# Graph attention and convolution over edges: VectorE's parts of the first stage split and reordered, softmax loads and operations regrouped, input copies waited for at their readers

**Trace summary.** The page is one execution under the profiler, slowest core; times in us unless marked ns, Lnnn a source line. Parts: engine busy times, 40 slices in busy tenths (PEclk is TensorE's granted clock), DMA queues, the critical chain, the costliest instruction groups (busy, mean ns, idle before and its releaser), DMA issues. The chain is left out here.

```text
span 2501.1 us, 52479 instructions
## 1 busy us (share of the span) xinstructions
PE 2212.6 (88%) x12620; PEld 1572.0 (63%) x12620; DVE 2032.1 (81%) x6014; ACT 1404.6 (56%) x3163; POOL 1789.6 (72%) x1974
## 2 busy tenths in 40 slices
PE   0899999999999999999993699999959999999993
PEld 0566666666666666666662588888836666666662
DVE  1799997999999999988975688888728888888883
ACT  0666665666666666656651366667624444444442
POOL 2788887788888888877861266666646878888884
PEclk9999998999999999989986799999969999999997
DMA  5566565666666666655671467777646666666661
GB/s 170 171 198 191 185 197 152 181 196 187 197 186 184 188 194 187 189 173 179 182 159 48 127 214 223 228 231 231 209 139 165 174 174 178 182 185 188 190 198 42
DMA packets 277221, 448.54 MB, mean 179 GB/s; under 512 B 92514, under 2 KB 108456, under 8 KB 276946
## 3 DMA queue, kind: packets, MB, share of 16 engines
q1 hardware_dynamic: 199474, 309.42, 41.5%
q0 software_dynamic: 48896, 73.00, 11.8%
q10 hardware_dynamic: 28800, 65.55, 6.9%
HBM read 290.60 MB, written 171.76 MB: 185 GB/s over the span
## 5 line engine op out<-in xcount | busy, mean ns | idle before, releaser
L554 POOL DMA_INDIRECT xg<-in_x,sidx x208 | 220.2, 1059 | 114.2 <-issue 61.9
L1168 POOL DMA_INDIRECT x<-x1d,tidx x200 | 226.0, 1130 | 91.5 <-issue 71.0
L554 POOL DMA_INDIRECT xg<-in_x,didx x208 | 233.8, 1124 | 70.5 <-issue 70.5
L1509 POOL DMA_INDIRECT out_rows<-od,tidx x200 | 223.7, 1119 | 57.0 <-issue 56.7
L1496 POOL DMA_INDIRECT xg<-x,sidx x200 | 209.5, 1047 | 65.0 <-issue 59.8
L620 PE MATMUL banks<-rad,w_sb 64*96 64x512 f32 (+1 forms) x500 | 171.3, 644 | 55.3 <-DVE p_s L836 35.5
L766 ACT ACTIVATE x1n<-xn,shift,r 128x160 f32<-128x160 f32 x400 | 175.1, 511 | 39.0 <-ACT outn L798 32.7
L798 ACT ACTIVATE outn<-un,shift,r 128x160 f32<-128x160 f32 x400 | 174.7, 513 | 6.7 <-POOL shift L594 6.6
L1638 ACT ACTIVATE agg<-banks 128x192 f32<-128x192 f32 x200 | 66.3, 331 | 198.2 <-PE banks L1588 198.1
L697 PE MATMUL banks<-w_sb,Ts 128*128 128x96 f32 x800 | 160.1, 283 | 3.8 <-ACT Tv L781 1.8
L687 PEld LDWEIGHTS banks<-id_sb,x1n 128*128 128x128 f32 (+1 forms) x800 | 92.8, 135 | 105.9 <-issue 105.8
(11 more groups left out here) (237 smaller groups left out, 7135.3 us busy)
## 6 DMA issues: line engine op xcount, KB each, us to landing
ybc<-edge_rows SPq DMA_DIRECT2D x250, 192.0 KB
xn<-in_x SPq DMA_DIRECT2D x100, 320.0 KB, 4.8
x<-x1n ACTq DMA_DIRECT2D x100, 320.0 KB, 4.9
out_rows<-outn ACTq DMA_DIRECT2D x100, 320.0 KB, 2.4
ybc<-edge_rows SPq DMA_DIRECT2D x100, 256.0 KB
dline<-dst_line SPq DMA_DIRECT2D x100, 256.0 KB
self_rows<-selfo SPq DMA_DIRECT2D x50, 384.0 KB
selfo<-self_rows SPq DMA_DIRECT2D x50, 384.0 KB
```

The lines of the kernel that those rows point to most:

```text
L554: pool.indirect_dma_start(out=xg[u][:, side * TG + t, :], out_offset=None, in_=x, in_offset=bass.IndirectOffsetOnAxis(ap=idx[:, t:t + 1], ...
L1168: pool.indirect_dma_start(out=x1, in_=x1d[u][:, t, :], in_offset=None, out_offset=bass.IndirectOffsetOnAxis(ap=tidx[u][:, t:t + 1], axis=0 ...
L1509: pool.indirect_dma_start(out=out, in_=od[u][:, t, :], in_offset=None, out_offset=bass.IndirectOffsetOnAxis(ap=tidx[u][:, t:t + 1], axis=0 ...
```

**Timings so far.**

| what | value |
|---|---|
| median of 3 runs | 2498.77 us (2496.46 to 2502.05) |
| profiled execution, its own time / span | 2502.9 us / 2501.1 us |
| busy in the span: PE, DVE, ACT, POOL | 2212.6, 2032.1, 1404.6, 1789.6 us |
| busy in 800 to 1100 us (first stage): PE, DVE, ACT, POOL | 286.28, 278.39, 201.09, 246.34 us of 300 |
| granted TensorE clock, same stretch | 1.00 of full |
| busy in 1250 to 1400 us (end of the first stage, softmax): PE, DVE | 88.75, 87.68 us of 150 |
| last input copy issued / first load of the first stage issued | 18.18 us / 37.02 us |
| first gather of the first stage issued | 41.15 us |

**Computes.**

```python
s_n, v_n = _equiv_layernorm(s, v, gamma_s, beta_s, gamma_v)
msg_s = (s_n @ Ws_src)[src] + (s_n @ Ws_dst)[dst]
msg_v = (v_n . Wv_src)[src] + (v_n . Wv_dst)[dst]
m1_s, m1_v = _cg_tp(msg_s, msg_v, y0, y1, *split(rbf @ W_rbf))
a = sum(leaky((m1_s @ W_alpha).reshape(e, H, AS_)) * alpha_dot)
ex = exp(a - segment_max(a, dst)[dst]); alpha = ex / segment_sum(ex, dst)[dst]
val_s = m1_s @ Ws_val; val_v = (m1_v . Wv_val) * sigmoid(val_s @ Wg)
m2_s, m2_v = _cg_tp(sigmoid(val_s), val_v, y0, y1, w2...)
out = node + project(segment_sum(alpha * values(m2_s, m2_v), dst))
x = _layernorm(x + out)          # then the second layer, likewise
```

**Patch.** VectorE's functions of the first stage are cut into smaller ones, and `period` lists them in another order. The statistics of a node group (`bn_stats`) and their merging (`bn_aggr`) are now apart, with other parts between them; for the second node group the merging of the output statistics (`node_mean_out`, 1) stands in the next half. `norm_start` stands first. The lists of the other engines are as before. In the softmax, four loads of `a_seg` become one, those of `dq_i` are issued by ScalarE, which also converts them, and some VectorE operations are merged. The preamble's copies are waited for in two lots in the first stage.

```diff
     (preamble, SyncE)
-    for a, b in zip((src_idx, dst_idx, dst_cols, dst_next, dst_line, edge_rows, y_edge), given.values()):
-        sp.dma_start(a, b).then_inc(copied, 16)
-    sp.wait_ge(copied, 112)
+    sp.dma_start(src_idx, given["src_idx"]).then_inc(idx_copied, 16)
+    sp.dma_start(dst_idx, given["dst_idx"]).then_inc(idx_copied, 16)
+    sp.dma_start(edge_rows[:, 0:CHUNK], given["edge_rows"][:, 0:CHUNK]).then_inc(idx_copied, 16)
+    for a, b in ((y_edge, "y_edge"), (dst_cols, "dst_cols"), (dst_next, "dst_next"), (dst_line, "dst_line")):
+        sp.dma_start(a, given[b]).then_inc(copied, 16)
+    sp.dma_start(edge_rows[:, CHUNK:cols], given["edge_rows"][:, CHUNK:cols]).then_inc(copied, 16)
     (first stage, SyncE)
-    sp.dma_start(y_all[:], y_edge).then_inc(y_all_in, 16)
+    sp.wait_ge(idx_copied, 48)
     for u in range(2):
         load_idx(0, u)
+    for u in range(2):
         load_rbf(0, u)
...
+    sp.wait_ge(copied, 80)
+    sp.dma_start(y_all[:], y_edge).then_inc(y_all_in, 16)
     halves(sp, ITERS, 3, period)
     (first stage, VectorE: norm_start keeps the sums; centre, radial_features are its rest;
      node_norm -> node_norm, node_mean; node_sum -> node_sum, node_add, node_stats, node_mean_out;
      products -> product_s, product_dot; gated -> gated, gated_product, spread;
      add_outer -> add_outer, sum_outer)
     def period(i, u):
+        at(NORM, norm_start)
         at(CLOSE, add_outer)
-        at(NORM, norm_start)
+        at(NORM, centre)
+        at(CLOSE, sum_outer)
+        at(NORM, radial_features)
+        node(ATTEND, node_mean_out, 1)
         at(ATTEND, attended)
         node(NORM, node_norm, 0)
         at(NORM, norm_squares)
+        node(NORM, node_mean, 0)
         node(MESSAGE, node_sum, 0)
-        at(MESSAGE, products)
+        at(MESSAGE, product_s)
+        node(MESSAGE, node_add, 0)
+        at(MESSAGE, product_dot)
         at(ATTEND, gated)
+        node(MESSAGE, node_stats, 0)
+        at(ATTEND, gated_product)
+        node(MESSAGE, node_mean_out, 0)
+        at(ATTEND, spread)
         at(MESSAGE, product_next)
         at(NORM, norm_end)
         at(MESSAGE, products_left)
         node(MESSAGE, node_sum, 1)
         node(NORM, node_norm, 1)
+        node(MESSAGE, node_add, 1)
+        node(NORM, node_mean, 1)
+        node(MESSAGE, node_stats, 1)
     (softmax)
-    for h in range(HEADS):
-        sp.dma_start(a_seg[h * ITERS:(h + 1) * ITERS, :], a_rows[h]...).then_inc(m_in, 16)
-        sp.dma_start(dq_i[h * ITERS:(h + 1) * ITERS, :], dst_line).then_inc(m_in, 16)
+    sp.dma_start(a_seg[:], a_rows.rearrange("h (q c) -> (h q) c", c=CHUNK)).then_inc(m_in, 16)
     sp.dma_start(hm[:], head_mask).then_inc(m_in, 16)
     (ScalarE)
+    for h in range(HEADS):
+        act.dma_start(dq_i[h * ITERS:(h + 1) * ITERS, :], dst_line).then_inc(m_dq, 16)
+    act.wait_ge(m_dq, 16 * HEADS)
+    nc.scalar.activation(dq[:], dq_i[:], ACT.Copy).then_inc(m_dqf, 1)
     (VectorE)
-    dve.wait_ge(m_in, 16 * (2 * HEADS + 1))
-    v.memset(step[:], -BIG)
-    then(v.tensor_copy(dq[:], dq_i[:]))
-    then(v.tensor_tensor(step[:, 1:CHUNK], dq[:, 1:CHUNK], dq[:, 0:CHUNK - 1], ALU.is_equal))
+    v.memset(step[:, 0:1], -BIG)
+    v.memset(step[:, CHUNK:CHUNK + 1], -BIG)
+    dve.wait_ge(m_dq, 16 * HEADS)
+    then(v.tensor_tensor(step[:, 1:CHUNK], dq_i[:, 1:CHUNK], dq_i[:, 0:CHUNK - 1], ALU.is_equal))
     then(v.tensor_scalar(step[:, 1:CHUNK], step[:, 1:CHUNK], 1.0, BIG, ALU.subtract, ALU.mult))
+    dve.wait_ge(m_in, 32)
...
     for k, c in enumerate((0, CHUNK - 1)):
-        then(v.tensor_scalar(other[:], dq[:], dq[:, c:c + 1], 1.0, ALU.is_equal, ALU.subtract))
-        then(v.tensor_scalar(other[:], other[:], BIG, carry_col[:, k:k + 1], ALU.mult, ALU.add))
-        then(v.tensor_tensor(top_[:], top_[:], other[:], ALU.max))
+        then(v.tensor_scalar(other[:], dq[:], dq[:, c:c + 1], -BIG, ALU.not_equal, ALU.mult))
+        then(v.scalar_tensor_tensor(top_[:], other[:], carry_col[:, k:k + 1], top_[:], ALU.add, ALU.max))
```

More of the change, by code:

```diff
@@ L268, in build @@
         grid_in, line_in, rows_in, placed = sem("grid_in"), sem("line_in"), sem("rows_in"), top_sem("placed")
-        copied, permuted = sem("copied"), sem("permuted")
+        idx_copied, copied, permuted = top_sem("idx_copied"), top_sem("copied"), sem("permuted")
         disorder, total, flag_ok, raw = sem("disorder"), sem("total"), sem("flag_ok"), sem("raw_line")
@@ L290, in _ @@
                     sp.dma_start(grid_next[:], next_grid).then_inc(grid_in, 16)
-                    for a, b in zip((src_idx, dst_idx, dst_cols, dst_next, dst_line, edge_rows, y_edge), given.values()):
-                        sp.dma_start(a, b).then_inc(copied, 16)
-                    sp.wait_ge(copied, 112)
+                    sp.dma_start(src_idx, given["src_idx"]).then_inc(idx_copied, 16)
[3 more added lines that the diff above has]
+                        sp.dma_start(a, given[b]).then_inc(copied, 16)
+                    cols = edge_rows.shape[1]
+                    sp.dma_start(edge_rows[:, CHUNK:cols], given["edge_rows"][:, CHUNK:cols]).then_inc(copied, 16)
                     sp.wait_ge(flag_ok, 1)
@@ L841, in norm_start, with centre @@
                         v.tensor_reduce(sums[u][:], xg[u][:, :, 0:CS], mybir.AxisListType.X, ALU.add).then_inc(s0["sums_ok"], 1)
+                    def centre(i, u):
                         wait_old(dve, s0["zT_vd"], i, u)
@@ L849, in norm_start, with radial_features @@
                         last.then_inc(s0["xc_ok"], 1)
+                    def radial_features(i, u):
                         dve.wait_ge(rbf_in[u], 64 * i + 64)
@@ L859, in norm_squares @@
                         v.tensor_reduce(ssq[u][:, 1, :], sq_v[:], mybir.AxisListType.X, ALU.add).then_inc(s0["ssq_ok"], 1)
-                        dve.wait_ge(s0["ssq_ok"], new(i, u))
                     def norm_end(i, u):
@@ L872, in norm_end, with product_s, product_dot @@
                                         ALU.mult).then_inc(s0["z_ready"], 1)
-                    def products(i, u):
+                    def product_s(i, u):
                         product(i, u, msgs, "msgs_sb", 128, 2, "w_s", p_s, "p_s", "svy_ps")
+                    def product_dot(i, u):
                         product(i, u, msgv, "msgv_sb", 96, 0, "w_vv0", p_vv0, "p_vv0", "av_ps")
@@ L900, in gated, with gated_product @@
                         v.tensor_tensor(valv[u][:], valv[u][:], E(u, 0)[0:96, :], ALU.add).then_inc(s0["valv_sum"], 1)
+                    def gated_product(i, u):
                         dve.wait_ge(s0["valv_sum"], new(i, u))
@@ L903, in gated, with spread @@
                         v.scalar_tensor_tensor(valv[u][:], gate[u][0:96, :], 1.0, valv[u][:], ALU.add, ALU.mult).then_inc(s0["valv_sb"], 1)
+                    def spread(i, u):
                         dve.wait_ge(s0["valv_sb"], new(i, u))
@@ L914, in add_outer, with sum_outer @@
                                         .unsqueeze(3).broadcast_to([P, TG, 3, CV]), ALU.mult).then_inc(s0["uy_sb"], 1)
+                    def sum_outer(i, u):
+                        o = out_tiles(u)
                         dve.wait_ge(s0["uy_sb"], new(i, u))
@@ L925, in node_norm, with node_mean @@
                         last.then_inc(sn["x1_bn"], 1)
+                    def node_mean(i, n):
+                        u, turns = n % 2, 2 * i + n // 2
                         dve.wait_ge(sn["x1_bn"], new_node(i, n))
@@ L943, in node_sum, with node_add @@
                         last.then_inc(sn["gv_ready"], 1)
+                    def node_add(i, n):
+                        u, turns = n % 2, 2 * i + n // 2
                         wait_old_node(dve, sn["out_b"], i, n)
@@ L947, in node_sum, with node_stats @@
                                                ).then_inc(sn["u_ready"], 1)
+                    def node_stats(i, n):
+                        u, turns = n % 2, 2 * i + n // 2
                         dve.wait_ge(sn["u_ready"], new_node(i, n))
@@ L951, in node_sum, with node_mean_out @@
                         last.then_inc(sn["u_bn"], 1)
+                    def node_mean_out(i, n):
+                        u, turns = n % 2, 2 * i + n // 2
                         dve.wait_ge(sn["u_bn"], new_node(i, n))
@@ L985, in build @@
             sem = sem_in(ctx)
+            m_dq, m_dqf = sem("m_dq"), sem("m_dqf")
             m_in, m_t, m_ev, m_dve, m_act = sem("m_in"), sem("m_t"), sem("m_ev"), sem("m_dve"), sem("m_act")
@@ L1003, in _ @@
                 def _(sp):
-                    for h in range(HEADS):
-                        sp.dma_start(a_seg[h * ITERS:(h + 1) * ITERS, :], a_rows[h].rearrange("(q c) -> q c", c=CHUNK)).then_inc(m_in, 16)
-                        sp.dma_start(dq_i[h * ITERS:(h + 1) * ITERS, :], dst_line).then_inc(m_in, 16)
+                    sp.dma_start(a_seg[:], a_rows.rearrange("h (q c) -> (h q) c", c=CHUNK)).then_inc(m_in, 16)
```

(7 more changed lines are left out.)

**Forecast.** The prediction took GpSimd, without slack in the first stage, to bound the kernel through a loop with VectorE's late merge. It summed 2499 + 225 (loop) - 16 (start and softmax) = 2708 us and forecast 2705 us, range 2610 to 2755 us.

**After the run.** Run time went up by 14.3%.

The changed kernel takes 2858.02 us (median of 4 runs, 2857.47 to 2859.93) beside 2499.92 us of the kernel before in the same comparison (2496.46 to 2502.05): a ratio of 1.1435, 95% interval 1.1416 to 1.1455. The profiled execution has a span of 2856.7 us, 355.6 us more than before.

A forecast was written before the change was run, and what follows sets the result against it.

The forecast's parts named there:

- GpSimd sets the pace of the first stage: First stage: GpSimd has no slack, working 24.5 us back to back per half with a wait of 0.63 us at most.
- The loop through the late merge: First stage: GpSimd's half, gather landing, VectorE's parts and merge make 29.2 us, 4.6 us more over about 49 halves: +225 us.
- a calmer DVE may give POOL back a little: First stage: a less busy VectorE might shorten GpSimd's work, taking the half from 29.9 us at most to 29.2 us.
- The start: Ahead of the first sum: the first gather no longer waits for all the copies, -10 us of 52.8 us.
- The softmax: Softmax: it waits 17.9 us for its loads and runs some operations less, -6 us.

**Why the prediction had the direction right and the size too small.**

The main cause of the 358 us: VectorE's merge of the second node group's output statistics was placed behind sums that wait for GpSimd's last gather of a half, while GpSimd wants that merge first in its next half, to take the inverse roots. The two engines then wait for each other in turn, and the first stage takes 1546.2 us for 1288.5 us. Moving that one line back took 214 us out of the stage, and adding it alone to the kernel before put 210.5 us in. Most of the rest is a copy in the preamble that kept 9% of the DMA engines' time busy: +101.6 us ahead of the first sum.

- **GpSimd sets the pace of the first stage** although TensorE and VectorE are busier: borne out, but not apart from TensorE. In 800 to 1100 us of the kernel before GpSimd waited 9.8 us for VectorE and ScalarE, and TensorE 12.2 us, so both have little slack. The wait of 0.63 us at most that the prediction read is that of one half; the longest in this stretch was 2.0 us. What only GpSimd waits for, the late merge, lengthened the stage by 210.5 us. A less busy VectorE did not shorten it: with both merges back where they were and the copy repaired, VectorE was busy for 268.86 us and not 278.39 us of those 300, and the stage took 1294.4 us.
- **The loop through the late merge**: right in its mechanism, mis-sized in one term. The prediction summed GpSimd's half (24.5 us), the landing of the gather (1.8 us) and VectorE's parts up to the merge (3.7 us) to at most 29.9 us, then took 0.7 us off because "a calmer DVE may give POOL back a little", and forecast +225 us. The mean half is 30.19 us and the stage lost 257.7 us. In one half of its trace GpSimd took 25.4 us (991.48 to 1016.91), the landing 1.6 us and VectorE's parts up to GpSimd's start 3.4 us. So the term that was too small is GpSimd's half: it gave nothing back and grew by 0.9 us. In that half the first destination gather took 2.21 us and one preparation of a root 1.95 us, beside 1.82 and 0.53 us in the half of the kernel before. Why they took longer was not tried. This is 33 us of the miss.
- **A second loop, not foreseen.** The first node group's merge was also put later, behind a product that waits for TensorE. It is hidden while the first loop is longer. With the second group's merge moved back alone, GpSimd waited 1.5 us for it in every half and the stage stayed at 1332.3 us; with the first group's add, statistics and merge back as well it took 1294.4 us, 38 us less.
- **The start, forecast at -10 us, was +101.6 us: the step that failed.** The prediction gave the copies themselves no term and only looked at who waits for them. But the one contiguous copy of `edge_rows` (3,224 KB, landed after 12.8 us) had become two, the second of 31 rows of 25,600 columns in a wider array, and that shape moved 3,100 KB at some 27 GB/s. Its last bytes were there at about 141 us. The index loads for the first gather, issued by 32.8 us, landed only then, and SyncE's loads behind them took up to 15 us each to issue. Written as 16 x 31 pieces, the same bytes landed in 15.5 us, the first sum came at 47.4 us and the kernel took 2747.6 us. Written as 31 x 16 of the same pieces it took 2856.3 us. The Trainium skill has the rule for it (DMA: Bandwidth & Descriptors, Why a DMA increments its semaphore by 16 and not by 1): the number of engines is the largest up to 16 that divides the slowest dimension of both sides, which makes one engine of 31 and 16 of 16. The traces agree: a DMA share of 0.09 with 31 slowest (one busy engine of 16 is 0.06, and a few small loads come on top) and of 0.93 with 16 slowest.
- **The softmax, forecast at -6 us, gave -4.4 us**: right in kind. The waits ahead of it shrank by 1.4 us only, from 17.9 to 16.5 us; the rest is dropped operations.

The forecast was 2705 us with a range of 2610 to 2755 us. Of the 153 us to the measured 2858 us, 112 us are the start (+101.6 for -10) and 33 us the half. The other 8 us are small: 3 us by which the forecast lay under its own sum of 2708 us, 1.6 us of the softmax, and differences between runs. With only the copy's shape repaired the kernel took 2747.6 us, inside the range.

**What to carry to other kernels.**

In a software pipeline of engines that each work through a fixed list, look for an engine that hardly waits, however modest its busy share, as the one that may set the pace, and before an operation is moved, follow the loop through its consumer: whatever is listed ahead of it is now ahead of the consumer too, with all that it waits for. Put small results that another engine wants early ahead of anything that waits for that engine's last work. And when a copy is split so that a part can be waited for sooner, look at the shape of what is left, not only at its bytes.

**What the runs showed of the hardware.**

- **A copy's slowest dimension set its rate, by a factor of nearly eight.** 3,100 KB from HBM to HBM took about 120 us with 31 rows slowest and 15.5 us with 16 pieces slowest; cutting the rows into shorter pieces without changing the order of the dimensions changed nothing (first sum at 154.9 us beside 154.4 us).
- **A slow copy held up the queue that issued it.** While it ran, SyncE's issues of loads of 2 KB took up to 15.05 us each and not 0.4 us, with 9% of the DMA engines' time in use. And loads already issued landed only behind it: index loads issued by 32.8 us let GpSimd start at 142.8 us.
- **TensorE's granted clock was lower where its waits were longer.** In 800 to 1100 us it was 1.00 of full before, with 286.28 us of matmuls in 300 us, and 0.91 in the changed kernel, where TensorE waited up to 5.1 us at a time. With the second group's merge moved back the longest of these waits was 2.5 us, and the clock was 1.00 again. The windows view of the changed kernel and then of that one (busy us and instructions of TensorE, its weight loads, VectorE, ScalarE, GpSimd; granted clock, DMA share, GB/s):

```profile
800.00:1100.00 300.00, 252.33 (x1271) 166.60 (x1270) 215.52 (x604) 164.77 (x352) 205.59 (x247) 0.91 0.51 153
800.00:1100.00 300.00, 273.55 (x1512) 175.32 (x1511) 255.99 (x716) 190.17 (x418) 235.53 (x288) 1.00 0.59 182
```

Over the whole first stage the same 6,500 matmuls took 1285.8 us for 1211.3 us, at a mean granted clock of 0.92 for 0.97. Whether the lower clock lengthened the half was not tried by itself.
